# Decoder block: GpSimd issues the transfers of softmax sums and reciprocals, and converts masks in quarters

**Profiler page.** How to read it: one execution, slowest core, us unless ns; L and a number is a source line. 1 busy time by engine, 2 the same in 40 slices (tenths; PEclk the granted TensorE clock), 3 DMA queues, 4 the chain that set the end, 5 groups by cost and what they waited for, 6 DMA issues and landing times.

```text
span 1397.2 us, 17492 instructions
## 1 busy us (share of the span) xinstructions
PE 1118.1 (80%) x5042; PEld 617.6 (44%) x5075; DVE 893.7 (64%) x1414; ACT 682.7 (49%) x1190; POOL 595.5 (43%) x334
## 2 busy tenths in 40 slices
PE   6765177778887878887999999999921999999990
PEld 1221033343343333344333434443611999999980
DVE  4888699999998989976766766764230233222325
ACT  2555456546645744633666556666310443444422
POOL 1112598997987988943405023000045112111112
PEclk8887599998999999998999999999965999999995
DMA  5700110300300200027444344120872111111104
GB/s 172 207 1 1 72 69 1 120 6 11 120 0 15 90 30 15 0 85 232 132 119 152 91 139 147 50 60 16 292 273 90 35 38 34 34 37 38 38 23 184
DMA packets 68964, 114.15 MB, mean 82 GB/s; under 512 B 12170, under 2 KB 48970, under 8 KB 66602
## 3 DMA queue, kind: packets, MB, share of 16 engines
q1 hardware_dynamic: 57530, 98.01, 21.6%
q0 software_dynamic: 3408, 9.33, 1.9%
q10 hardware_dynamic: 7976, 6.21, 1.4%
HBM read 83.99 MB, written 31.71 MB: 83 GB/s over the span
## 4 chain that ended last, share of the span: by engine, by line
PE 49%; POOL 14%; issue 12%; DVE 7%; DMA 3%; ACT 3%; ACTq 1%; POOLq 0%; another core or an unknown queue 0%; DVEq 0%; SPq 0%
PE bank L1019 10%; POOL arena L1352 10%; PE bank L1030 10%; PE bank L845 4%; PE bank L749 4%; PE bank L858 4%; PE bank L833 4%; PE bank L847 3%; POOL sorted_x L1427 2%; DVE arena L1524 2%; PE bank L816 2%; PE bank L800 2%; DVE arena L1566 2%; POOL arena L1345 1%; PE bank L872 1%
## 5 line engine op out<-in xcount | busy, mean ns | idle before, releaser
L1352 POOL TENSOR_TENSOR arena<-arena 128x1024 f32<-128x1024 f32 x128 | 297.2, 2354 | 2.5 <-POOL arena L1345 2.2
L1524 DVE TENSOR_TENSOR_SCAN arena<-bank,arena 128x1024 f32<-128x1024 f32 x128 | 290.6, 2280 | 9.0 <-ACT bank L1139 8.6
L749 PE MATMUL bank<-arena,cst 128*128 128x512 f32 x512 | 250.6, 624 | 2.3 <-DVE arena L1548 1.9
L1139 ACT ACTIVATE bank<-arena 128x511 f32 (+1 forms) x256 | 166.0, 681 | 145.3 <-DVE arena L1524 144.9
L1601 DVE CUSTOM_DVE_ANT_0 arena<-bank,arena 128x512 bf16<-128x512 f32 x256 | 173.0, 689 | 94.3 <-PE bank L833 93.3
L1187 ACT ACTIVATE arena<-bank 128x512 f32<-128x512 f32 x256 | 150.8, 598 | 116.4 <-PE bank L847 85.9
L1282 ACT ACTIVATE arena<-bank,arena 128x128 f32<-128x128 f32 x312 | 89.2, 370 | 178.7 <-PE bank L1019 178.7
L725 PE MATMUL bank<-arena,onehot 96*128 (+1 forms) x256 | 82.7, 406 | 109.8 <-DVE arena L1566 96.6
L1433 POOL DMA_INDIRECT results<-arena,place_of x39 | 53.7, 1377 | 237.7 <-DVE arena L1801 237.7
L749 PEld LDWEIGHTS bank<-arena,cst 128*128 128x128 f32 x512 | 101.4, 200 | 104.7 <-issue 85.5
L1019 PE MATMUL bank<-arena 128*128 128x128 f32 x1248 | 147.0, 276 | 0.1
(11 more groups left out here) (183 smaller groups left out, 1457.2 us busy)
## 6 DMA issues: line engine op xcount, KB each, us to landing
arena<-b_rows SPq DMA_DIRECT2D x16, 1024.0 KB, 4.8
arena<-in_we SPq DMA_DIRECT2D x16, 1024.0 KB, 13.0
arena<-oper SPq DMA_DIRECT2D x31, 448.0 KB, 5.2
oper<-arena SPq DMA_DIRECT2D x84, 128.0 KB, 1.9
arena<-sorted_x SPq DMA_DIRECT2D x39, 128.5 KB
arena<-in_mask SPq DMA_DIRECT2D x4, 1024.0 KB, 6.4
arena<-in_maskT SPq DMA_DIRECT2D x4, 1024.0 KB, 5.6
arena<-results SPq DMA_DIRECT2D x8, 512.0 KB, 6.6
```

The lines of the kernel that those rows point to most:

```text
L749: last = nc.tensor.matmul(ybank, ident, hs[:, u % RH, j, :], start=q == 0 and j == 0, stop=q == NQ - 1 and j == QN - 1)
L1139: last = nc.scalar.activation(dA[:, u % RA, j, 1:], delta[:, c, tok(b, L - 1, 1)], ACT.Exp, scale=A_neg[:, c, n:n + 1])
L1352: nc.gpsimd.tensor_tensor(hs[:, u % RH], dx[:, c % 2:c % 2 + 1, :].broadcast_to([P, QN, L]), Ball[:, q * QN:(q + 1) * QN, :], ALU.mult).th ...
L1524: nc.vector.tensor_tensor_scan(h, banks[:, u % RA * QN * L:(u % RA + 1) * QN * L], h, 0.0, ALU.mult, ALU.add).then_inc(scan_done, 1)
```

**Timings so far.**

- time, median of 3 (range): 1397.92 us (1396.99 to 1399.13)
- profiled execution: time, span: 1398.97 us, 1397.2 us
- 660 to 984 us: TensorE busy: 313.28 of 324 us
- 660 to 984 us: ScalarE, VectorE, GpSimd busy: 205.41, 205.35, 59.35 us
- 660 to 984 us: granted TensorE clock: 0.99
- mask conversion on GpSimd, 128x2048: 7.1 us each, 6 in all

**Reference program.**

```python
Q = (query @ W_q.T).reshape(b, q_len, 16, 16).transpose(0, 2, 1, 3)
K = ...; V = ...
scores = jnp.einsum('bhqd,bhkd->bhqk', Q, K) * scale + bias      # bias from positions and slopes
scores = jnp.where(mask[:, None, :, :] == 0, -jnp.inf, scores)
m = jnp.max(scores, axis=-1, keepdims=True)
e = jnp.exp(scores - m)
attn = e / (1.0 + jnp.sum(e, axis=-1, keepdims=True))
out = jnp.einsum('bhqk,bhkd->bhqd', attn, V)
out = out.transpose(0, 2, 1, 3).reshape(b, q_len, DIM) @ W_o.T
```

**Change tried.** The three functions that issue the small transfers move from ScalarE's program to GpSimd's. GpSimd's program goes step by step instead of sequence by sequence, with the transfers between its other work. A mask is converted in four instructions of 128x512 that each count one on the semaphore. SyncE loads the transposed mask after the operand stores of a sequence instead of ahead of them.

```diff
             def load_mask(b):
-                past(sp, mk_done, b)
+                past(sp, mk_done, TT * b)
...
             def load_mask_t(b):
-                sp.wait_ge(mq_done, b + 1)
+                sp.wait_ge(mq_done, TT * (b + 1))
...
             for b in range(1, B):
-                load_mask_t(b)
                 for i in range(SIDES * DC):
                     store_operands(b, i)
+                load_mask_t(b)
...
# ScalarE
-            def spread_sums(k):
...
-            def store_inverses(k):
...
-            def load_inverses(k):
...
                     if n == 2 and k:
                         sums(k - 1)
-                        spread_sums(k - 1)
-                    if n == 8 and k:
-                        store_inverses(k - 1)
-                    if n == 11 and k:
-                        load_inverses(k - 1)
...
# GpSimd
+            def spread_sums(k):
+
+                pool.wait_ge(os_done, k + 1)
+                past(pool, st_inv, 16 * (k - 1))
+                pool.dma_start(rinv[:, k % 2, :], osum[HD:P:HP, k % 2, :].rearrange("j (p i) -> j p i", p=HP)).then_inc(ld_sums, 16)
+
+            def store_inverses(k):
+                pool.wait_ge(rinv_done, k + 1)
+                past(pool, ld_inv, 16 * (k - 1))
+                pool.dma_start(inv_rows[k % 2].rearrange("j (p i) -> (j p) i", p=HP), rinv[:, k % 2, :]).then_inc(st_inv, 16)
+
+            def load_inverses(k):
+                pool.wait_ge(st_inv, 16 * (k + 1))
+                past(pool, on_done, k)
+                pool.dma_start(inv, inv_rows[k % 2].rearrange("j (o t) -> j o t", o=1).broadcast_to([HG, HP, L])).then_inc(ld_inv, 16)
+
+            def mask_addends(b, t):
                 pool.wait_ge(ld_mq, 16 * (b + 1))
                 past(pool, max_done, STEP * G * (b - 1))
-                nc.gpsimd.tensor_scalar(mq[:, b % 2], mask_i, 0.0, MASKED, ALU.is_equal, ALU.mult).then_inc(mq_done, 1)
-
-            def mask_addends_t(b):
+                nc.gpsimd.tensor_scalar(mq[:, b % 2, t], mask_i[:, t], 0.0, MASKED, ALU.is_equal, ALU.mult).then_inc(mq_done, 1)
+
+            def mask_addends_t(b, t):
...
-            for b in range(B):
-                if b + 1 < B:
-                    mask_addends(b + 1)
+            for k in range(STEPS):
+                b, g = divmod(k, G)
+                ahead = b + 1 < B
+                if k:
+                    spread_sums(k - 1)
+                if ahead and g == 0:
                     third_part(b + 1, 0)
+                if ahead and g == 1:
+                    third_part(b + 1, 3)
+                if ahead and g == 3:
+                    mask_addends_t(b + 1, 1)
+                if k:
+                    store_inverses(k - 1)
+                if ahead and g == 0:
+                    mask_addends(b + 1, 0)
                     third_part(b + 1, 1)
-                    mask_addends_t(b + 1)
+                if ahead and g == 1:
+                    mask_addends(b + 1, 2)
+                if ahead and g == 3:
+                    mask_addends_t(b + 1, 2)
+                if k:
+                    load_inverses(k - 1)
+                if ahead and g == 0:
                     third_part(b + 1, 2)
-                    third_part(b + 1, 3)
-                if b:
+                    mask_addends(b + 1, 1)
+                if ahead and g == 1:
+                    mask_addends(b + 1, 3)
+                if b and g == 2:
                     row_scales(b - 1)
+                if ahead and g == 2:
+                    mask_addends_t(b + 1, 0)
+                if ahead and g == 3:
+                    mask_addends_t(b + 1, 3)
             row_scales(B - 1)
```

More of the change, by code:

```diff
@@ L601, in _ @@
                 load_operands(G * b + G - 1)
-            sp.wait_ge(mk_done, B)
+            sp.wait_ge(mk_done, TT * B)
             sp.dma_start(rw1, a["rw1"].rearrange("(c p) e -> p c e", p=P)).then_inc(ld_fw, 16)
@@ L839, in scores_t @@
                 if n == 0:
-                    pe.wait_ge(mk_done, b + 1)
+                    pe.wait_ge(mk_done, TT * (b + 1))
                 if n < HG:
@@ L1193, in sums @@
                 nc.scalar.activation(osum[:, k % 2, :], bank[4][:, :], ACT.Identity, bias=cst[:, C_PLUS:C_PLUS + 1]).then_inc(os_done, 1)
-            def spread_sums(k):
-                act.wait_ge(os_done, k + 1)
-                past(act, st_inv, 16 * (k - 1))
-                act.dma_start(rinv[:, k % 2, :], osum[HD:P:HP, k % 2, :].rearrange("j (p i) -> j p i", p=HP)).then_inc(ld_sums, 16)
-            def store_inverses(k):
-                act.wait_ge(rinv_done, k + 1)
-                past(act, ld_inv, 16 * (k - 1))
-                act.dma_start(inv_rows[k % 2].rearrange("j (p i) -> (j p) i", p=HP), rinv[:, k % 2, :]).then_inc(st_inv, 16)
-            def load_inverses(k):
-                act.wait_ge(st_inv, 16 * (k + 1))
-                past(act, on_done, k)
-                act.dma_start(inv, inv_rows[k % 2].rearrange("j (o t) -> j o t", o=1).broadcast_to([HG, HP, L])).then_inc(ld_inv, 16)
             def keep_piece(k, place, part):
@@ L1364, in _ @@
                 batch(b, False)
-            def mask_addends(b):
+            def spread_sums(k):
[11 more added lines that the diff above has]
+            def mask_addends(b, t):
                 pool.wait_ge(ld_mq, 16 * (b + 1))
                 past(pool, max_done, STEP * G * (b - 1))
-                nc.gpsimd.tensor_scalar(mq[:, b % 2], mask_i, 0.0, MASKED, ALU.is_equal, ALU.mult).then_inc(mq_done, 1)
-            def mask_addends_t(b):
+                nc.gpsimd.tensor_scalar(mq[:, b % 2, t], mask_i[:, t], 0.0, MASKED, ALU.is_equal, ALU.mult).then_inc(mq_done, 1)
+            def mask_addends_t(b, t):
                 pool.wait_ge(ld_mk, 16 * (b + 1))
                 past(pool, s2_mm, STEP * G * (b - 1))
-                nc.gpsimd.tensor_scalar(mk[:, b % 2], mask_i, 0.0, MASKED, ALU.is_equal, ALU.mult).then_inc(mk_done, 1)
+                nc.gpsimd.tensor_scalar(mk[:, b % 2, t], mask_i[:, t], 0.0, MASKED, ALU.is_equal, ALU.mult).then_inc(mk_done, 1)
             def third_part(b, i):
@@ L1598, in row_max @@
                 if m % (STEP * G) == 0:
-                    dve.wait_ge(mq_done, k // G + 1)
+                    dve.wait_ge(mq_done, TT * (k // G + 1))
                 dve.wait_ge(s1_mm, m + 1)
@@ L1670, in _ @@
             dve.wait_ge(ld_mq, 16)
-            nc.vector.tensor_scalar(mq[:, 0], first_masks[:, 0], 0.0, MASKED, ALU.is_equal, ALU.mult).then_inc(mq_done, 1)
+            nc.vector.tensor_scalar(mq[:, 0], first_masks[:, 0], 0.0, MASKED, ALU.is_equal, ALU.mult).then_inc(mq_done, TT)
             for m in range(LEAD):
@@ L1676, in _ @@
                     dve.wait_ge(ld_mk, 16)
-                    nc.vector.tensor_scalar(mk[:, 0], first_masks[:, 1], 0.0, MASKED, ALU.is_equal, ALU.mult).then_inc(mk_done, 1)
+                    nc.vector.tensor_scalar(mk[:, 0], first_masks[:, 1], 0.0, MASKED, ALU.is_equal, ALU.mult).then_inc(mk_done, TT)
             for k in range(STEPS):
```

**Effect.** About level: a run takes 0.47% less time than it did.

The changed kernel takes 1390.37 us (median of 6 runs, 1388.08 to 1394.21) against 1397.45 us before (6 runs, 1395.04 to 1399.31): the ratio is 0.9953, 95% interval 0.9933 to 0.9972, or 7 us less. The profiled execution took 1394.21 us with a span of 1392.4 us, the slowest of the six.

What follows compares the result with a forecast made beforehand. The prediction took TensorE to set the pace in the attention stage, with ScalarE's exponentials delaying it. Its sum was 1397.9 - 5.1 (gaps) - 1 (issues) + 2 (new waits) = 1393.8, about 1394 us, range 1389 to 1402.

Steps and rivals of the forecast that it cites:

- The two gaps: Attention stage: TensorE idles 1.92 and 1.46 us behind late store landings; with 1.7 us lower clock, removal saves 5.1 us.
- The issues: ScalarE's three transfer issues per attention step, mostly in its idle time (first 0.54 us); removing them saves 1 us.
- GpSimd's issue: Moved attention transfers on GpSimd: 1.48 us to issue, landing 2.9 us from issue; the slower issue was held to fit.
- the strongest way to the other side: Three GpSimd transfers of 4.4 us delay VectorE's normalisation some 1 us in 15 steps: near 1408 us; slower, chance 0.2.
- New waits: Waits added in the attention stage by transfers on GpSimd and the later transposed mask: 2 us set against the gain.

**Why the prediction was right, and where its sizes were off.**

**What set the outcome.** ScalarE made the exponentials that TensorE waits for, and issued three transfers among them; its program is followed in order, so exponentials stood behind a store that landed late (7.5 us of waits on ScalarE in two steps) and behind the issues themselves (0.54, 0.32 and 0.55 us, medians). Taking the transfers out of that program made the kernel faster: with the transfers alone moved to GpSimd it took 1389.24 us (ratio 0.9936, interval 0.9914 to 0.9958), as little as the whole change at 1390.37 (0.9953, 0.9933 to 0.9972). The rest of the change, masks in quarters and later loads, gives nothing of it: without the moved transfers it made the kernel slower, 1409.87 us (1.0084, 1.0060 to 1.0107). Below, a step is one of the fifteen stretches between ScalarE's copies of the sums, one copy for each group of four heads; together they went from 300.43 to 294.32 us.

**The two gaps.** The prediction put them at 5.1 us: TensorE's idle 1.46 and 1.92 us, and 1.7 us for the lower clock behind the later one. (The 3.99 us that it reads as lying behind the store's landing are ScalarE's wait until that landing.) Those two steps became 2.26 and 4.03 us shorter, 6.3 in all, but not all of that is the gaps. With the transfers left on ScalarE and only the mask load held back, the gaps went from these steps too, and the steps became 1.93 and 3.71 us shorter, 5.6 in all; the other 0.3 us in each came back when the sums' transfer alone was put back on ScalarE. So the cause was right and the term close. Part of a gap may hide in the modelled ends of the matmuls ahead of it; no run tested that.

**The issues.** The prediction held that ScalarE's issues mostly stand in its idle time and gave 1 us for them. This is the term that was most mis-sized. Four steps without a gap became 0.80, 0.31, 0.75 and 0.79 us shorter, 2.7 in all, and putting only the sums' transfer back brought 0.88, 0.60, 0.76 and 0.78 us back. The two steps with gaps hold 0.3 us each, and the second step 0.8, which shows with the transfers alone moved (18.67 us for 19.46). That makes 4.1 us. ScalarE is busy for 205 of the stage's 324 us, but in these steps the issue of 0.54 us stands right between the copy of the sums and the next exponential, and TensorE has nothing else to do there. In steps with projections the same issue costs nothing (21.70 us before and after). The profile before had this in its waits: TensorE idled 7.4 us behind exponentials, 4.0 of them outside the two gaps, and 0.8 of those are left after.

**GpSimd's issue.** The prediction took 1.48 us from GpSimd's indirect transfers of the expert stage. The three transfers took 0.73, 0.58 and 0.73 us (medians), and the store landed 2.0 us from issue in the median (1.7 from ScalarE). The load took 5.2 us to land, more than the 4.4 assumed, but VectorE's waits for it fell from 20.3 us in seven waits to 11.0 in four. So the strongest way to the other side, three transfers of 4.4 us in a row that hold up VectorE in each step, never came: eight of the fifteen steps were as long as before within 0.11 us, and six were shorter. The Trainium skill ("DMA: Bandwidth & Descriptors", "Issuing engines are not separate DMA queues") says that transfers run on the same 16 DMA engines whichever engine starts them, and that starting them elsewhere saves only the time of the issue. The trace agrees on the first half: beside a full set of engines the sums were late from either queue, used 6.7 us behind the start of the issue from GpSimd's and 6.0 from ScalarE's. Here the move saved more than the issue, because the wait ahead of a transfer moved with it.

**New waits.** The prediction set 2 us against the gain, without naming where. The profile has one place, the second step, where the sums met the transposed mask that the change loads 30 us later. The step grew by 3.13 us, from 19.46 to 22.59; with the transfers alone moved, that mask stays early and the step takes 18.67 us, so the wait costs 3.9: TensorE's idle of 2.11 us and a granted clock of 0.69 and 0.50 over the 4 us behind it. It takes both parts of the change: with the sums' transfer back on ScalarE and the mask late, the step took 20.01 us.

**The sum.** 5.6 for the gaps, 4.1 for the issues and 0.3 in small steps, less 3.9 for the new wait, is the 6.1 us that the profile shows in the attention. The spans of the two profiled executions differ by 4.8 us and the medians by 7, so what the other stages add is not told apart from noise. Forecast were 4 us, so the time fell near the lower end of the range. The signs of the terms were right; the issues were given a quarter of what they cost and the new waits half, and these two errors of 3.1 and 1.9 us, of opposite sign, in part made up for each other. That the forecast came this close is partly luck.

**Was it the collision, not the queue?** The changed kernel also loads the mask later, so that the store no longer meets it. That alone does not pay: with the transfers on ScalarE and only the mask load held back until the store had landed, the kernel took 1397.37 us (ratio 0.9987, 0.9971 to 1.0003). The two gaps went, 1.9 and 3.7 us, and came back one step later, 3.9 and 1.6 us, behind the next transfer. What the rest of the change, the masks and the order of loads, does beside the moved transfers is less sure: 1390.37 and 1389.24 us are not told apart, but the profiles show 294.32 us of attention with it and 290.58 without, and the second step accounts for it (22.59 and 18.67 us). That speaks against the later load of the transposed mask; the quartered conversions by themselves were not run.

**What to carry to other kernels.**

Look at what stands in an engine's program behind a transfer it issues, and behind a wait for an earlier transfer to land: on the engine that feeds the bottleneck even half a microsecond counts, in those steps where nothing else fills the bottleneck. Move such transfers to an engine whose own work can wait. There they could also go out when their data was ready and not at a fixed place; what that gives by itself was not tested. Price the issues from the bottleneck's list of waits, not from the issuing engine's mean idle time. And keep other large loads away from the moved transfers too: here one late load took back 3.9 us. Moving a large load out of the way of one small transfer only helps if it does not meet the next one: here it took the gap with it.

**What the runs showed of the hardware.**

VectorE's product of the reciprocals (two operands in SBUF, 128x512) takes 0.69 us in all 15 steps of the kernel before. Beside a 7.1 us mask conversion on GpSimd it took 2.18 and 1.61 us with the mask load held back, and 2.37 and 2.70 us with the transfers alone moved. It began 2.4 to 3.4 us into the conversion, and in all four cases it ended 2.0 us ahead of the conversion's end by the profile: a later start made it shorter by as much. So it waited for a fixed point of the conversion. Products that began later in one were not held: in the kernel before, two that lay wholly beside a conversion began 4.9 and 5.3 us into it and took 0.69 us. The Trainium skill ("SBUF — State Buffer", "SBUF: two separate sides") says that a VectorE instruction with two SBUF inputs and a GpSimd instruction that reads SBUF lock each other out of the ports they share for a whole instruction. The trace agrees with a lock, but one that is given back before the conversion's end as the profile has it, whose spans on GpSimd are rough. In the changed kernel the product met a quartered conversion twice, 1.3 and 1.6 us into its 1.92 us, and took 0.69 us there as in all 15 steps.

After a gap TensorE's next matmuls can run at the lower clock: with the transfers left on ScalarE and the rest of the change made, the granted clock from 788 to 792 us was 0.76 around a gap of 3.13 us and 0.50, the lower level of 1.2 GHz, from 792 to 794 us, and the matmuls behind it took 0.61 us where they took 0.38 ahead of it. Such a gap costs more than its idle time. Not each gap did: behind the 1.46 us of the kernel before, and behind 1.42 us with the mask load held back, the clock stayed at 1.00.
